# Turning the third and fourth query tile ahead of the second's scaling, and refining the softmax reciprocal in the sums' PSUM bank

## The chip, the cores and the metric

The kernel runs on one core of a Trainium2 chip. The metric is the device time of one launch, in microseconds (us), as the median of several runs. TensorE does the matrix products, VectorE (DVE in the profile), ScalarE (ACT) and GpSimd (POOL) the elementwise work, SyncE (SP) most transfers.

## What is computed

A small language-model block over 4 sequences of 512 tokens, model width 64, all in float32:

```python
h = sum(emb_table[x shifted by i, i] for i in range(5))
q, k, v = projections of layernorm(h)          # 16 query heads, one key/value head, width 64
q, k = rmsnorm(rope(q)), rmsnorm(rope(k))
mask = (cols <= rows) & (rows - cols <= 128)
h = h + (softmax(q @ k.T / 8 masked) @ v) @ wo.T
h = h + shared_mlp(layernorm(h)) + sum of the top 2 of 4 experts, weighted by a softmax
```

## The kernel before

The 4 sequences (batches) are cut into tiles of 128 tokens, so there are U = 16 tiles, four in each batch. For every tile u = 4 b + s the attention goes through these steps, each on its own engine, with semaphores between them:

- `project_q(u)` on TensorE multiplies the tile's normalised input with the query weights into the two PSUM banks `Q`.
- `turn(u)` on VectorE applies the rotary factors: three products (L769, L770, L772) out of `Q` into `t1` and `t2`. `add_turned(u)` on GpSimd (L333) adds them into `qr`.
- `square_q(u)` on ScalarE (L541), `query_sums(u)` on VectorE (L794), `root_q(u)` on ScalarE (a logarithm, L524, and an exponent, L526) and `query_root(u)` on VectorE (`refine`, L713 to L715, three small operations with both inputs in SBUF) give the inverse norm of each head. `scale_q(u)` on GpSimd (L340) applies it.
- `transpose_q(u, half)` on TensorE writes the transposed queries into `Q` (L1088), `keep_qT` on ScalarE copies them out (L555).
- `scores(u, k)` for k = 0 to 3 (L1114, L1122, L1138) fills the two banks `SS` with the scores of four heads, and `exps(u, k)` on ScalarE (L562) takes the exponential. Each waits for the other, since there is one pair of banks.
- `weigh_own` and `weigh_side` (L1145, L1156) sum the weights (`DN`) and the weighted values (`VA`, `VB`) into the three banks `O`. `near_reciprocal(u)` on ScalarE (L569, L571) takes exp(-ln(sum)) into `r0`. `divide(u)` on VectorE refines it by one Newton step (L802, L803, through the SBUF tile `nw`) and scales the values by it (L808). The sums of tile u + 1 wait for this, as the banks are the same.
- `output_T` (L1167) and `output` (L1174) project the result, `add_y` (L814) adds it to `h`.

Keys go a similar way once in a batch: `norm_scale("XT", b)` and `transpose_x("XT", b)` (L1035), `keep_xT(b)`, `project_kv(b)`, `keep_kv(b)`, `turn_keys(b)` and `scale_keys(b)` on GpSimd, `key_sums(b)` and `key_root(b)` on VectorE, `root_k(b)` on ScalarE, `transpose_k(b)` (L1053). The bank `M` is used in turn by many stages in the fixed order of `_fills()`. The feed-forward part of an earlier batch is spread over the turns in the same way; its `gate_max` (L824) reads a bank `M` that `transpose_k` fills next. GpSimd also issues the gathers of the embedding rows, four for a batch (L294), and `add_rows(b)` adds the shifted rows that SyncE has copied next to each other.

No planner orders this. Each engine has one queue, in program order, written out by hand: first a start-up sequence for tiles 0 to 2, then a loop over u ("turn u" in the text), in which the branches on u, b and s place each step. An instruction that waits holds all that stand behind it on its engine. In the kernel before, the start-up sequence of VectorE turns tile 2 after the scaling of tile 1, GpSimd issues `gather(2)` between `scale_q(2)` and `add_turned(3)` in turn 0, and the stages `XT` and `KV` of batch 1 stand in turns 0 and 1.

## Time and profile before

| what | value |
|---|---|
| time, median of 3 runs | 325.0 us (324.84 to 326.93) |
| profiled execution: time | 329.61 us |
| profiled execution: span, first to last instruction | 327.5 us |
| TensorE busy | 281.3 us |
| VectorE busy | 203.9 us |
| ScalarE busy | 156.6 us |
| GpSimd busy | 127.8 us |
| mean granted TensorE clock | 0.943 of full speed |

Busy time counts computing instructions only. TensorE's busy time includes what a lower granted clock adds to it. The profile is one execution, so steps of it are measured against its own span.

### The profile page before, as it was taken

How to read it: one execution, taken by the hardware profiler on the slowest of the kernel's cores; microseconds unless marked ns; L12 is line 12 of the kernel's file. 1: busy time of each engine (PE TensorE's matmuls, PEld its weight loads, DVE VectorE, ACT ScalarE, POOL GpSimd, SP SyncE). 2: the span in 40 equal slices, each digit the busy share in tenths (PEclk: the TensorE clock that was granted, in tenths of full speed). 3: DMA queues.
4: the chain of work that ended last, by engine and by line, in shares of the span. 5: the costliest groups of instructions: out<-in, count | busy, mean ns of one | idle time of the engine just before them, and what ended most of it. 6: DMA issues, size and time to landing. Idle time of an engine off the chain costs nothing.

```text
span 327.5 us, 7892 instructions
## 1 busy us (share of the span) xinstructions
PE 281.3 (86%) x3287; PEld 142.6 (44%) x3287; DVE 203.9 (62%) x406; ACT 156.6 (48%) x288; POOL 127.8 (39%) x119
## 2 busy tenths in 40 slices
PE   8998862298997989889989979899899988997694
PEld 2454431164534454454434455444344743335423
DVE  1275988215839677892849695969287643535724
ACT  1024541346447454756566464656566353622250
POOL 4642745517553642834422496222225400005100
PEclk9999996569999999999999999999999997997769
DMA  7402000220000212000000000000000000000000
GB/s 290 139 21 54 1 2 20 68 46 16 2 0 2 53 41 56 3 0 3 2 2 2 2 0 2 2 3 19 0 2 2 2 2 16 4 0 1 0 18 16
DMA packets 9777, 7.49 MB, mean 23 GB/s; under 512 B 8831, under 2 KB 8847, under 8 KB 9743
## 3 DMA queue, kind: packets, MB, share of 16 engines
q1 hardware_dynamic: 8831, 3.42, 3.9%
q0 software_dynamic: 768, 2.62, 2.8%
q10 hardware_dynamic: 144, 0.96, 0.8%
q8 instruction: 26, 0.43, 0.5%
q14 instruction: 8, 0.07, 0.1%
HBM read 4.90 MB, written 0.52 MB: 17 GB/s over the span
## 4 chain that ended last, share of the span: by engine, by line
PE 50%; DVE 18%; POOL 5%; issue 5%; ACT 4%; ACTq 0%; DVEq 0%; POOLq 0%
PE O L1145 11%; PE SS L1114 6%; DVE nw L803 5%; PE O L1156 5%; PE M L1167 4%; PE SS L1122 2%; PE Q L1060 2%; DVE t L769 2%; POOL qr L333 2%; PE M L1206 2%; PE Q L1193 2%; DVE o L808 2%; PE M L1174 2%; DVE nw L802 1%; DVE t L770 1%
## 5 line engine op out<-in xcount | busy, mean ns | idle before, releaser
L562 ACT ACTIVATE pT<-SS,shift 128x768 f32<-128x768 f32 x64 | 57.5, 899 | 32.2 <-PE SS L1138 31.9
L1114 PE MATMUL SS<-qT,kT 64*64 64x256 f32 x512 | 45.6, 413 | 17.7 <-ACT pT L562 16.8
L333 POOL TENSOR_TENSOR qr<-t 128x1024 f32<-128x1024 f32 x15 | 35.4, 2359 | 56.7 <-DVE t L772 56.6
L340 POOL TENSOR_TENSOR qs<-qr,qstat 128x1024 f32<-128x1024 f32 x14 | 26.7, 1910 | 59.7 <-DVE qstat L715 59.7
L814 DVE TENSOR_TENSOR h<-h,M 128x64 f32<-128x64 f32 x15 | 3.3, 221 | 52.1 <-PE M L1174 52.1
L1145 PE MATMUL O<-pT,vw 128*32 128x512 f32 x240 | 31.5, 598 | 0.0
L1114 PEld LDWEIGHTS SS<-qT,kT 64*64 64x64 f32 x512 | 14.6, 135 | 38.0 <-issue 32.9
L803 DVE SCALAR_TENSOR_TENSOR nw<-nw,r 128x512 f32<-128x512 f32 x16 | 30.1, 1880 | 0.6
L769 DVE TENSOR_TENSOR t<-Q,early 128x1024 f32<-128x1024 f32 x16 | 19.5, 1221 | 15.1 <-PE Q L1060 15.0
L1156 PE MATMUL O<-pT,vw 64*32 64x256 f32 x480 | 28.8, 388 | 0.0
L1122 PE MATMUL SS<-qT,kT 64*64 64x128 f32 x512 | 27.9, 279 | 0.0
L794 DVE TENSOR_REDUCE qstat<-qsq 128x16 f32<-128x1024 f32 x16 | 19.4, 1213 | 9.5 <-ACT qsq L541 9.4
L569 ACT ACTIVATE r<-O 128x512 f32<-128x512 f32 x15 | 9.0, 598 | 33.3 <-PE O L1156 33.3
L1122 PEld LDWEIGHTS SS<-qT,kT 64*64 64x64 f32 x512 | 21.2, 138 | 8.1 <-issue 0.9
L541 ACT ACTIVATE qsq<-qr 128x1024 f32<-128x1024 f32 x14 | 14.7, 1052 | 14.6 <-POOL qr L333 14.4
L369 POOL TENSOR_TENSOR wb<-gw,late 128x1024 f32<-128x1024 f32 x3 | 5.7, 1901 | 40.2 <-DVE gw L858 40.2
L1138 PE MATMUL SS<-far,unit_m 64*64 64x256 bf16 (+1 forms) x256 | 20.8, 285 | 0.0
L1145 PE MATMUL O<-pT,ones 128*32 128x512 f32 x120 | 16.3, 615 | 3.6 <-DVE o L808 3.6
L1156 PE MATMUL O<-pT,ones 64*32 64x256 f32 x240 | 19.1, 388 | 0.0
L808 DVE SCALAR_TENSOR_TENSOR o<-O,nw 128x1024 f32<-128x1024 f32 x15 | 18.4, 1225 | 1.1 <-PE O L1156 0.6
L1060 PE MATMUL Q<-proj,xT 64*128 64x512 f32 x64 | 18.3, 649 | 0.5 <-ACT xT L443 0.5
L294 POOL DMA_INDIRECT emb<-in_table,idx x16 | 15.5, 966 | 7.6 <-issue 3.8
(225 smaller groups left out, 512.8 us busy)
## 6 DMA issues: line engine op xcount, KB each, us to landing
early<-in_early ACTq DMA_DIRECT2D x1, 933.0 KB, 4.8
late<-in_late SPq DMA_DIRECT2D x1, 718.0 KB, 6.1
proj<-in_proj SPq DMA_DIRECT2D x1, 546.0 KB, 4.7
out_h<-h SPq DMA_DIRECT2D x4, 128.0 KB, 2.0
near<-emb SPq DMA_DIRECT2D x3, 127.0 KB
near<-emb SPq DMA_DIRECT2D x3, 126.0 KB
near<-emb SPq DMA_DIRECT2D x3, 125.0 KB
near<-emb SPq DMA_DIRECT2D x3, 124.0 KB
```

The lines of the kernel that those rows point to most:

```text
L333: pool.tensor_tensor(qr[u % 2][:, :, :], t1[u % 2][:, :, :], t2[u % 2][:, :, :], ALU.add).then_inc(s_qr, 1)
L340: pool.tensor_tensor(qs[u % 2][:, :, :], qr[u % 2][:, :, :], qstat[u % 2][:, 4, :].unsqueeze(2).broadcast_to([P, H, D]), ALU.mult).then_in ...
L562: act.activation(pT[u % 2][:, k].rearrange("p r j c -> p r (j c)"), SS[:, :, 0:J * KEYS], ACT.Exp, bias=shift[:, 1:2]).then_inc(s_p, 1)
L769: dve.tensor_tensor(t1[u % 2][:, :, :], q, cos.broadcast_to([P, H, D]), ALU.mult)
L803: link(dve.scalar_tensor_tensor(nw[:, :], nw[:, :], 2.0, r0[:, :], ALU.subtract, ALU.mult))
L808: dve.scalar_tensor_tensor(o[u % 2][:, :, :], both, -1.0, nw[:, :].unsqueeze(1).broadcast_to([P, 2, S]), ALU.mult, ALU.mult).then_inc(s_o, 1)
L1060: last = pe.matmul(to[:, r, :], xT[b % 2][rows, t * P:(t + 1) * P], pc("wq", rows), start=True, stop=True)
L1114: pe.matmul(both[cols, r, :, 0:P], keys[rows, at:at + D], qt[rows, 2 * k:2 * k + 2, :], start=True, stop=False, skip_group_check=True)
L1122: pe.matmul(both[cols, r, :, P:KEYS], keys[rows, at:at + D], qt[rows, 2 * k:2 * k + 2, seen], start=False, stop=False, skip_group_check=True)
L1138: last = pe.matmul(dst, unit_m[rows, :], src, start=False, stop=True, skip_group_check=True)
L1145: pe.matmul(sums(u, x)[32 * g:32 * g + 32, :], w, pT[u % 2][:, g].rearrange("p r j c -> p (r j) c")[:, :, 0:P], start=True, stop=False, sk ...
L1156: last = pe.matmul(sums(u, x)[32 * g:32 * g + 32, :].rearrange("p (i q) -> p i q", q=P)[:, :, seen], v, pT[u % 2][rows, g].rearrange("p r ...
```

## The change

In the start-up sequence tile 2 is turned before the key sums and the scaling of tile 1, and tile 3 is turned behind that scaling, out of turn 0; GpSimd adds tile 2 before it scales the keys, and tile 3 before the gathers of batch 2. TensorE projects tile 3 right behind the first sums of tile 0. ScalarE squares tile 2 before it copies tile 1's transposed queries, and takes its root behind the first reciprocal. The stages of batch 1 (`norm_scale`, `transpose_x`, `keep_xT`, `project_kv`, `keep_kv`, `key_sums`, the roots) move one turn or half a turn back. In `divide`, the first product of the Newton step is written into the PSUM bank of the sums instead of the SBUF tile `nw`, and the second operation reads it there. The number of instructions stays the same.

```diff
--- before.py
+++ after.py
@@ -392,8 +392,9 @@
             turn_first_keys()
             add_rows(1)
             turn_keys(0)
+            add_turned(2)
             scale_keys(0)
-            add_turned(2)
+            add_turned(3)
             pool.wait_ge(s_late, 16)
             for u in range(U):
                 b, s = u // TILES, u % TILES
@@ -409,7 +410,7 @@
                     scale_keys(b + 1)
                 elif s == 3 and b + 2 < B:
                     add_rows(b + 2)
-                if u + 3 < U:
+                if 0 < u and u + 3 < U:
                     add_turned(u + 3)
             base_steps(B - 2)
             pool.wait_ge(s_hb, 1)
@@ -590,30 +591,35 @@
             exps(0, 3)
             root_q(1)
             root_k(0)
+            square_q(2)
             keep_qT(1, 0)
             keep_qT(1, 1)
             keep_rest_kT()
             near_reciprocal(0)
-            root_x("XT", 1)
+            root_q(2)
             act.wait_ge(s_late, 16)
-            for u in range(U):
+            for u in range(1, U):
                 b, s = u // TILES, u % TILES
-                if u:
-                    exps(u, 0)
-                if u + 2 < U:
+                exps(u, 0)
+                if u + 2 < U and u != 2:
                     square_q(u + 2)
                 if 1 < u < U - 1:
                     keep_qT(u + 1, 0)
                     keep_qT(u + 1, 1)
-                if u:
-                    exps(u, 1)
-                if s == 1 and b + 1 < B:
+                if u == 2:
+                    keep_kv(1)
+                exps(u, 1)
+                if u == 1:
+                    root_x("XT", 1)
+                elif s == 1 and b + 1 < B:
                     keep_xT(b + 1)
                 elif s == 3 and b + 1 < B:
                     keep_kT(b + 1)
-                if u + 2 < U:
+                if u == 2:
+                    root_k(1)
+                elif u + 2 < U:
                     root_q(u + 2)
-                if s == 2 and b + 1 < B:
+                if s == 2 and 0 < b < B - 1:
                     root_k(b + 1)
                 elif s == 3 and b >= 1:
                     relu_first(b - 1, 1)
@@ -625,8 +631,10 @@
                     relu_first(b - 1, 2)
                 if u >= 2:
                     keep_yT(u - 2)
-                if u:
-                    exps(u, 2)
+                exps(u, 2)
+                if u == 2:
+                    square_q(4)
+                    root_q(4)
                 if s == 0 and 0 < b < B - 1:
                     root_x("XT", b + 1)
                 elif s == 2 and b >= 1:
@@ -639,7 +647,7 @@
                     near_reciprocal(u - 1)
                 if s == 0 and b >= 2:
                     relu_second(b - 2, 0)
-                elif s == 1 and b + 1 < B:
+                elif s == 1 and 0 < b < B - 1:
                     keep_kv(b + 1)
                 elif s == 2 and b >= 1:
                     keep_fxT(b - 1)
@@ -648,8 +656,9 @@
                 if u == 1:
                     keep_qT(2, 0)
                     keep_qT(2, 1)
-                if u:
-                    exps(u, 3)
+                exps(u, 3)
+                if u == 1:
+                    keep_xT(1)
                 if u == U - 1:
                     root_x("FX", B - 1, slice(0, 2))
                 if s == 0 and b >= 2:
@@ -799,8 +808,8 @@
 
             def divide(u):
                 dve.wait_ge(s_r0, u + 1)
-                link(dve.tensor_tensor(nw[:, :], sums(u, DN), r0[:, :], ALU.mult))
-                link(dve.scalar_tensor_tensor(nw[:, :], nw[:, :], 2.0, r0[:, :], ALU.subtract, ALU.mult))
+                link(dve.tensor_tensor(sums(u, DN), sums(u, DN), r0[:, :], ALU.mult))
+                link(dve.scalar_tensor_tensor(nw[:, :], sums(u, DN), 2.0, r0[:, :], ALU.subtract, ALU.mult))
                 dve.wait_ge(s_pv, u + 1)
                 if u >= 2:
                     dve.wait_ge(s_mp, fill_no("yT", u - 2))
@@ -908,21 +917,28 @@
             turn(1)
             query_sums(1)
             add_early(1)
+            turn(2)
             key_sums(0)
             query_root(1)
             scale_early(1)
             key_root(0)
-            turn(2)
+            turn(3)
+            query_sums(2)
             dve.wait_ge(s_plus, 4)
             centre(1)
             deviation()
-            norm_scale("XT", 1)
+            query_root(2)
             for u in range(U):
                 b, s = u // TILES, u % TILES
                 if s == 3 and b >= 1:
                     gate_max(b - 1)
-                if u + 2 < U:
+                if u == 2:
+                    key_sums(1)
+                    key_root(1)
+                if 0 < u < U - 2:
                     query_sums(u + 2)
+                if u == 1:
+                    norm_scale("XT", 1)
                 if s == 0 and 0 < b < B - 1:
                     dve.wait_ge(s_plus, 4 * (b + 1))
                     centre(b + 1)
@@ -930,9 +946,9 @@
                 elif s == 1 and b >= 2:
                     gate_ranks(b - 2)
                     gate_weights(b - 2)
-                elif s == 2 and b + 1 < B:
+                elif s == 2 and 0 < b < B - 1:
                     key_sums(b + 1)
-                if u + 2 < U:
+                if 0 < u < U - 2:
                     query_root(u + 2)
                 if s == 2 and b >= 2:
                     add_shared(b - 2)
@@ -942,7 +958,7 @@
                     join_experts(0)
                     join_experts(1)
                     finish(b - 2)
-                if s == 2 and b + 1 < B:
+                if s == 2 and 0 < b < B - 1:
                     key_root(b + 1)
                 if u >= 2:
                     add_y(u - 2)
@@ -956,7 +972,7 @@
                     norm_scale("FX", b - 1)
                 elif s == 3 and b >= 1:
                     gate_probabilities(b - 1)
-                if u + 3 < U:
+                if 0 < u and u + 3 < U:
                     turn(u + 3)
                 if u == U - 1:
                     settled(U - 3)
@@ -1267,35 +1283,41 @@
             weigh_own(0, DN)
             weigh_own(0, VA)
             weigh_own(0, VB)
-            transpose_early(1, 0)
-            transpose_early(1, 1)
             weigh_side(0, DN, 0).then_inc(s_side, 1)
             weigh_side(0, VA, 1).then_inc(s_side, 1)
             weigh_side(0, VB, 0).then_inc(s_side, 1)
             pe.wait_ge(s_side, 1)
             weigh_side(0, DN, 1).then_inc(s_dn, 1)
-            transpose_k(0)
+            pe.wait_ge(s_qT, 2)
+            pe.wait_ge(s_qread, 3)
+            project_q(3).then_inc(s_q, 1)
+            transpose_early(1, 0)
+            transpose_early(1, 1)
             pe.wait_ge(s_side, 2)
             weigh_side(0, VA, 0).then_inc(s_side, 1)
             pe.wait_ge(s_side, 3)
             weigh_side(0, VB, 1).then_inc(s_pv, 1)
-            for u in range(U):
+            transpose_k(0)
+            for u in range(1, U):
                 b, s = u // TILES, u % TILES
-                if u:
-                    scores(u, 0)
+                scores(u, 0)
                 if 1 < u < U - 1:
                     pe.wait_ge(s_qs, u)
-                    pe.wait_ge(s_qread, min(u + 3, U))
+                    pe.wait_ge(s_qread, 4 if u == 2 else min(u + 3, U))
                     transpose_q(u + 1, 0)
                     transpose_q(u + 1, 1)
-                if s == 1 and b + 1 < B:
+                if u == 2:
+                    was_read("XT", 1)
+                    pe.wait_ge(s_qT, 8)
+                    project_q(4).then_inc(s_q, 1)
+                    project_kv(1)
+                if s == 1 and 0 < b < B - 1:
                     transpose_x("XT", b + 1)
                 elif s == 2 and b >= 2:
                     third(b - 2, 0)
                 elif s == 3 and b + 1 < B:
                     transpose_k(b + 1)
-                if u:
-                    scores(u, 1)
+                scores(u, 1)
                 if s == 0 and b >= 2:
                     pe.wait_ge(s_qT, 2 * u + 4)
                     first_pair(b - 2, 1)
@@ -1317,8 +1339,7 @@
                     if u == 2:
                         pe.wait_ge(s_late, 16)
                     output_T(u - 2)
-                if u:
-                    scores(u, 2)
+                scores(u, 2)
                 if u >= 2:
                     weigh_own(u - 1, VB)
                     weigh_side(u - 1, DN, 0).then_inc(s_side, 1)
@@ -1329,8 +1350,8 @@
                     if (u + 3) % TILES == 0:
                         was_read("XT", (u + 3) // TILES)
                     pe.wait_ge(s_qT, 2 * u + 4)
-                    if u == 0:
-                        pe.wait_ge(s_qread, 3)
+                    if u == 2:
+                        pe.wait_ge(s_qread, 5)
                     if s == 0 and b >= 2:
                         was_read("F4", b - 2)
                     elif s == 2 and b >= 2:
@@ -1344,7 +1365,7 @@
                     weigh_side(u - 1, DN, 1).then_inc(s_dn, 1)
                 if s == 0 and b >= 2:
                     second(b - 2, 0)
-                elif s == 1 and b + 1 < B:
+                elif s == 1 and 0 < b < B - 1:
                     project_kv(b + 1)
                 elif s == 2 and b >= 1:
                     transpose_x("FX", b - 1)
@@ -1355,12 +1376,9 @@
                     pe.wait_ge(s_qread, 4)
                     transpose_q(2, 0)
                     transpose_q(2, 1)
-                if u:
-                    scores(u, 3)
+                scores(u, 3)
                 if u == 1:
-                    was_read("XT", 1)
-                    pe.wait_ge(s_qT, 6)
-                    project_q(4).then_inc(s_q, 1)
+                    transpose_x("XT", 1)
                 if u >= 2:
                     pe.wait_ge(s_side, 4 * u - 2)
                     weigh_side(u - 1, VA, 0).then_inc(s_side, 1)
```

## Rows read from the trace of the kernel before

**Rows 1.** The page: busy time by engine, and TensorE's granted clock in 40 slices.

```profile
PE 281.3 (86%) x3287; PEld 142.6 (44%) x3287; DVE 203.9 (62%) x406; ACT 156.6 (48%) x288; POOL 127.8 (39%) x119
...
PE   8998862298997989889989979899899988997694
...
PEclk9999996569999999999999999999999997997769
```

**Rows 2.** Waits, 34 to 64 us: who waited for whom, us, times, longest.

```profile
PE SS L1114 <- ACT pT L562: 11.2, 2, 9.4
...
PE M L1035 <- DVE xn L724: 3.3, 1, 3.3
```

**Rows 3.** Timeline, 36 to 64 us: start, us, what, idle before and releaser.

```profile
36.03 1.13 PE L1060 MATMUL Q<-proj,xT 64*128 64x512 f32 x4
...
41.88 1.23 DVE L769 TENSOR_TENSOR t<-Q,early 128x1024 f32<-128x1024 f32 x1
...
44.65 2.36 DVE L706 SCALAR_TENSOR_TENSOR xc<-stat,h 128x256 f32<-128x256 f32 x1
...
51.04 0.31 ACT L524 ACTIVATE qstat<-qstat,early 128x16 f32<-128x16 f32 x1 [1.60 <-DVE qstat L794]
...
54.41 0.99 POOL L294 DMA_INDIRECT emb<-in_table,idx  x1
...
55.19 0.69 DVE L803 SCALAR_TENSOR_TENSOR nw<-nw,r 128x512 f32<-128x512 f32 x1
...
59.20 2.36 POOL L333 TENSOR_TENSOR qr<-t 128x1024 f32<-128x1024 f32 x1
...
61.59 1.06 ACT L541 ACTIVATE qsq<-qr 128x1024 f32<-128x1024 f32 x1 [9.20 <-POOL qr L333]
...
63.58 1.13 PE L1114 MATMUL SS<-qT,kT 64*64 64x256 f32 x8 [9.36 <-ACT pT L562]
```

**Rows 4.** Windows: busy us (count) by engine, granted clock, DMA.

```profile
50.00:51.00 1.00, 0.59 (x4) 0.35 (x4) 1.00 (x1) 0.00 (x0) 0.00 (x0) 0.97 0.00 0
...
71.00:72.00 1.00, 1.00 (x4) 0.37 (x4) 0.00 (x0) 0.88 (x1) 0.00 (x0) 0.79 0.18 41
```

**Rows 5.** The chain that ended last, 84 to 91 us.

```profile
84.21 1.23 DVE t L769
...
86.64 0.61 DVE nw L802
...
87.27 2.37 DVE nw L803
...
89.66 1.24 DVE o L808
```

**Rows 6.** GpSimd's timeline at 86 us; all 16 of L803 (ns min/median/max).

```profile
86.72 2.36 POOL L333 TENSOR_TENSOR qr<-t 128x1024 f32<-128x1024 f32 x1 [2.18 <-DVE t L772]
...
L803 DVE SCALAR_TENSOR_TENSOR nw<-nw,r x16: 691/2353/2642, 55.2 to 295.1; 128x512 f32<-128x512 f32 x16
```

**Rows 7.** Waits, 85 to 285 us.

```profile
PE SS L1114 <- ACT pT L562: 5.2, 7, 1.0
...
PE O L1145 <- DVE o L808: 3.6, 4, 1.2
...
PE M L1053 <- DVE ge L824: 3.3, 2, 1.7
```

**Rows 8.** TensorE's timeline, 67 to 92 us.

```profile
67.27 1.97 PE L1088 MATMUL Q<-early,qs 128*128 128x128 f32 x8
...
74.87 1.06 PE L1088 MATMUL Q<-early,qs 128*128 128x128 f32 x8 [1.70 <-DVE t L772]
...
76.78 1.07 PE L1145 MATMUL O<-pT,ones 128*32 128x512 f32 x8
...
91.03 1.07 PE L1145 MATMUL O<-pT,ones 128*32 128x512 f32 x8 [0.58 <-DVE o L808]
```

**Rows 9.** The page, costliest groups: busy us, mean ns of one, idle before.

```profile
L340 POOL TENSOR_TENSOR qs<-qr,qstat 128x1024 f32<-128x1024 f32 x14 | 26.7, 1910 | 59.7 <-DVE qstat L715 59.7
...
L794 DVE TENSOR_REDUCE qstat<-qsq 128x16 f32<-128x1024 f32 x16 | 19.4, 1213 | 9.5 <-ACT qsq L541 9.4
```

## The prediction

> **What bounds the kernel now.** I read the page first: TensorE is busy for 86% of the span, more than any other engine, and its digits stand at 8 and 9 but for slices 6 to 9, where they fall to 2 and then 0 and the granted clock reads 5 to 6 tenths [rows 1]. So there are two questions: what happens in that hole (about 46 to 74 us), and what still holds TensorE up in the regular turns behind it, where it is nearly full. Every microsecond of TensorE idle counts there; idle time elsewhere doesn't.
>
> The waits of the hole say that TensorE sat for 11.2 us in two waits on ScalarE's exponentials and for 3.3 us on the normalised input of batch 1 [rows 2]. The timeline shows why the exponential was late: it was not slow, it stood behind `square_q(3)`, which had waited 9.20 us for GpSimd's `add_turned(3)`; and that add started only at 59.20, because the four gathers of batch 2 (first one at 54.41) were queued ahead of it [rows 3]. So one GpSimd queue order made TensorE idle until 63.58 (9.36 us). The 3.3 us have a like cause: `centre(1)` and `norm_scale("XT", 1)` stand on VectorE before tile 2's sums, and `centre`'s second operation took 2.36 us (the DVE row at 44.65 [rows 3]), beside GpSimd's add of tile 2, as long as that add itself. The idle time also cost clock: granted 0.97 in 50 to 51 us, and back up only in 71 to 72 us (0.79) [rows 4], low for some 20.7 us in between.
>
> In the regular turns, the chain of waits repeats one pattern: projection ends, VectorE turns the queries (L769 to L772), refines the reciprocal (L802, L803), scales the output (L808), and TensorE's sums (L1145) follow [rows 5]. L803 takes 2.37 us there, but 0.69 us at 55.19, where GpSimd's engine was not computing [rows 3]. The same form, so the 1.68 us are waiting: GpSimd's add starts at 86.72 and ends at 89.08 [rows 6], and L803 ends 0.56 us after it. L802, which reads one operand from PSUM, took 0.61 us in that chain though most of it overlapped the add [rows 5, 6]. Over the 16 executions the longer form rules: the median is 2.35 and the least 0.69 us [rows 6]; asked by stretch, the same view has 4 short ones, the first and three of the last. From 85 us on, though, TensorE's waits that end with this divide are only 3.6 us (4 times, for `o`) and 3.3 us (twice, where `transpose_k` needs the bank that `gate_max` empties right behind the divide) [rows 7].
>
> **The change part by part.** *Refinement from the bank.* L802 now writes its product back into the bank of the sums, L803 reads that bank and `r0`. It then has one SBUF tensor, like L802 before, so I take 0.7 us for it: 12 executions by 1.66 us, 20 us off VectorE's busy time. L802's write into PSUM has no row: no VectorE operation of this kernel writes there. From below it could be some hundredths quicker; from above I allow a doubling to 1.3 us, since it reads and writes one bank. I take 0.7 (nearest row L802 itself). What TensorE gets of 1.66 us is at most what it waited: 3.6 us in four waits for `o`, the longest 1.2, and 3.3 in two at `transpose_k` [rows 7]. The first wait for `o` (0.58 us at 91.03 [rows 8]) I count below; the other five are 6.9 - 0.6 = 6.3 us, and each of them is no longer than 1.7. Next late behind them is nothing within the turn: TensorE's other idle times there (5.2 us on the exponentials) come from its own scores through ScalarE [rows 7], and stay. With the doubled write 1.06 us would be left for each, and the five would give 5.0 us.
>
> Beside this row the Trainium skill, "SBUF — State Buffer", section "Who interferes with whom", says that a VectorE instruction with two SBUF inputs contends with a GpSimd instruction that reads SBUF, and one with at most one SBUF input does not; by that rule, the trace agrees (2.37 against 0.61). A rule that speaks against the change is in "VectorE: DVE Perf Modes", section on the TRN2 errata: a PSUM source has a fixed 120 cycles where an SBUF source has 58, an estimate of 0.07 us more for each of two operations; by it each divide would gain 1.5 rather than 1.66 us, and the five waits above would give 6.0 rather than 6.3 us.
>
> *Tiles 2 and 3 turned early.* `turn(2)` goes ahead of `key_sums(0)`, `query_root(1)` and `scale_early(1)`; it began at 41.88, and can now begin when its projection ends, 36.03 + 1.13 = 37.2 [rows 3]; it takes 2.4 us (84.21 to L802's start at 86.64 [rows 5]), so to 39.6. GpSimd's `add_turned(2)` goes ahead of `scale_keys(0)`: about 40.4 to 42.8. What this delays: the small refinements of VectorE read two SBUF tensors and meet that add, as `centre` did at 44.65, so `query_root(1)` ends near 43.3, `scale_early(1)` near 45, and tile 1's transposes and scores come about 3 us later than before. That is covered, since tile 1's second exponential had waited until about 62.6, behind the square at 61.59 [rows 3]. Then `turn(3)` (its projection moved up to about 42 to 43, needing only tile 0's transposes read) runs 45.4 to 47.8, and `add_turned(3)`, now ahead of the gathers, 47.8 to 50.2. That is 9.0 us earlier than 59.20 [rows 3].
>
> *What is late next.* ScalarE's order in turn 1 is `exps(1,0)`, `square_q(3)`, `exps(1,1)`, `root_x`, `root_q(3)`, `exps(1,2)`. `root_q(3)` waits for VectorE's `query_sums(3)`, behind `query_root(2)` (about 52.0) and `divide(0)` (0.61 + 0.7 + 1.24 = 2.6 [rows 5], to 54.6): the sums take 1.21 [rows 9], the logarithm and exponent 0.6 (0.31 for the first [rows 3], the second less), so `exps(1,2)` starts at about 56.3, and the last two units of tile 1's scores hang on it. In the meantime GpSimd scales tile 2 (1.91 [rows 9], from 52.0) and then issues the four gathers (54.41 to 59.20, 4.8 us [rows 3]), which now stand ahead of `scale_q(3)`: 58.8 to 60.7. SyncE's near-row transfers of batch 2 follow the gathers at nearly the same time as before, and their reader `add_rows(2)` stands a turn and a half behind on GpSimd. At full clock tile 3's transposes run 60.9 to 62.0; two copies of ScalarE, and then, moved here, `project_q(4)`, `project_kv(1)` and a unit of scores (1.1 + 1.2 + 1.0) put the sums of tile 1 at 66.4, against 76.78 [rows 8]: 10.4 us gained. From there on to tile 2's sums it was 91.03 - 76.78 = 14.25 us [rows 8]; the root of tile 4 and batch 1's keys now wait for each other on VectorE and ScalarE (`keep_kv(1)`, `root_k(1)`, `root_q(4)`), but one divide is 1.66 us shorter: 13.5 us, to 79.9. That is 11.1 us at full clock.
>
> *The clock.* It is not going to be full, I think. It fell after a stretch in which TensorE had worked little, and in the new order TensorE does small bursts from 45.5 to 57 us, some 5 us of work in 12. Eight transposes took 1.97 us at the low level (1.2 GHz) and 1.06 at the high one (2.4 GHz) [rows 8]. Low from 51 to about 70 us, the bursts on the path (scores 1,3 and 2,0, transposes, projection, keys and values, scores 2,1: 6.4 us at full clock) cost as much again, less some 1.5 us that falls into waits: 4.9 us, so tile 1's sums come at 71.3. The stretch to tile 2's sums takes 13.9 us, as its start is still slowed, which gives 85.2: 5.8 us earlier than 91.03.
>
> *Stages of batch 1 later.* `norm_scale("XT", 1)`, its transpose, `keep_xT(1)` and `project_kv(1)` leave the place where TensorE waited 3.3 us, and go behind tile 1's scores; the cost is in the path above. The work itself is the same. The tail (after 260 us) changes only by the divide, whose last executions were already 0.69 us: nothing.
>
> Sum: 5.8 + 6.3 = 12.1 us. The profiled execution has a span of 327.5 us and a time of 329.6; the median of the three runs is 325.0, 1.4% less, and I take the 12 us off that too: 313.
>
> **The rivals.** (A) *Full clock*: the bursts of 45 to 57 us are enough to keep it up. For it: idle times of 1.7 us (before the transposes at 74.87 [rows 8]) left it up. Against: 5 of 12 us busy. 11.1 + 6.3 = 17.4, which gives 307.6. (B) *The divide gives nothing*: writing and reading one bank costs as much as the wait did, or the add still blocks L803, so the change doesn't do what it says there. 5.8 alone: 319. Against it is L802's own row. (C) *New waits eat the early gain*: ScalarE behind `root_q(3)`, and VectorE's small operations each meeting GpSimd adds that now come denser; tile 2's sums are then only 1.5 us earlier: 325 - 1.5 - 6.3 = 317. Its limit is that the chains above have each resource in its place; I see 2 to 3 us more, not 4.3. (D) *The other side*: the clock falls at 51 us and doesn't come back, because turns 1 to 3 have too many short waits. At the low level each microsecond costs 0.5 us of full-clock work. TensorE's work from 51 us to tile 2's sums is, by my count of its blocks, about 20 us, so a low clock throughout would put them at 51 + 2 x 20 = 91, no gain. Then 6.3 us are left, which another 12.6 us of low clock use up: from 91 + 12.6 = 104 us on it decides for slower, and low until 112 us would give 329. Against it: the clock came back in the trace after 8 us of nearly full work, and turn 2 has that.
>
> **How the numbers follow.** The forecast 0.5 (313, its own range 310 to 316), A 0.2 (307.6), B 0.12 (319), C 0.13 (317), D 0.05. A range of 306 to 319 leaves out D and part of B. What this kernel's measurement can tell from no change is about 1%, 3.3 us: all but D lie beyond it on the fast side, and D is split between no change and slower.
>
> **What would show it.** L803 at about 0.7 us in all 16, L802 at 0.7 to 0.8, VectorE's busy time near 184 us. No idle before L1145 in turns 3 to 6, and none or 0.1 us at `transpose_k`. `add_turned(3)` starting near 48 us, TensorE's longest wait in 40 to 75 us under 3 us, tile 2's sums at 80 to 86 us. The granted clock between 50 and 72 us decides between forecast and A. Wrong would be: L802 above 2 us, tile 2's sums past 89 us, or new TensorE waits behind 90 us that take the 6.3 us back.

## The result, and the profile after

| what | before | after |
|---|---|---|
| median, runs shown first | 325.97 us (4 runs, 324.84 to 328.04) | 314.47 us (4 runs, 312.13 to 315.41) |
| profiled execution: time, span | 329.61, 327.5 us | 312.13, 310.2 us |
| tile 1's, tile 2's sums begin | 76.78, 91.03 us | 65.58, 79.01 us |
| last output product begins, and from there to the end | 297.10, 30.4 us | 281.28, 28.9 us |

The ratio is 0.963, with a 95% interval of 0.955 to 0.971: 3.7% faster, 11.5 us by the medians, where 313.0 us had been forecast (306 to 319). The spans of the two profiled executions differ by more, 17.3 us, as the one of before is the slowest of its kernel and the one of after the fastest. Executions of one kernel differ by up to 2% here; the medians are of all executions, while ratios and their intervals leave out those more than 1.5% above the fastest of their kernel, and a single profile can stand at either end.

The page of after, busy time by engine, TensorE's slices and its granted clock (to be read against [rows 1]):

```profile
PE 276.4 (89%) x3287; PEld 141.1 (45%) x3287; DVE 184.9 (60%) x406; ACT 156.0 (50%) x288; POOL 126.5 (41%) x119
...
PE   8998975798789889999899979998998988997695
...
PEclk9999996899999999999999999999999999997895
```

VectorE lost 19.0 us of busy time; no engine's number of instructions changed. TensorE's digits in the hole are now 7, 5, 7 where they were 6, 2, 2 (the prediction's "and then 0" misread [rows 1]), and its clock shows a 6 and an 8 where it had 6, 5, 6.

Waits of the hole, 36 to 76 us, in the kernel after (who waited for whom: us in total, times, longest). The first line answers to the 11.2 us of [rows 2]; the second, for tile 1's scaled queries, was 1.0 us before:

```profile
PE SS L1130 <- ACT pT L563: 4.0, 5, 1.4
...
PE SS L1097 <- DVE qs L795: 1.7, 1, 1.7
```

Timeline of after, the steps that answer to [rows 3]. (L778 is the turn's first product, L722 the first small refinement, L333 the add of tile 3, L542 its square, L294 the first gather, L812 the second step of `divide(0)`, L525 the root of tile 3, L1104 its transposes.)

```profile
37.20 1.23 DVE L778 TENSOR_TENSOR t<-Q,early 128x1024 f32<-128x1024 f32 x1 [0.24 <-PE Q L1076]
...
40.80 1.87 DVE L722 TENSOR_TENSOR qstat<-qstat 128x16 f32<-128x16 f32 x1
...
47.37 2.35 POOL L333 TENSOR_TENSOR qr<-t 128x1024 f32<-128x1024 f32 x1 [1.15 <-DVE t L781]
...
49.80 1.05 ACT L542 ACTIVATE qsq<-qr 128x1024 f32<-128x1024 f32 x1
...
52.06 0.69 DVE L812 SCALAR_TENSOR_TENSOR nw<-O,r 128x512 f32<-128x512 f32 x1
...
53.61 0.99 POOL L294 DMA_INDIRECT emb<-in_table,idx  x1
...
55.17 0.31 ACT L525 ACTIVATE qstat<-qstat,early 128x16 f32<-128x16 f32 x1 [2.09 <-DVE qstat L803]
...
60.45 1.09 PE L1104 MATMUL Q<-early,qs 128*128 128x128 f32 x8 [0.82 <-POOL qs L340]
```

`turn(2)` began at 37.20 instead of 41.88, the add of tile 3 at 47.37 instead of 59.20, its square at 49.80 instead of 61.59 [rows 3]. The two new waits are where they were looked for: ScalarE 2.09 us in `root_q(3)` behind `divide(0)` and the sums, and TensorE 0.82 us for the queries that GpSimd scales behind its gathers. The small refinement L722 (16 numbers a partition) took 1.87 us, as it met GpSimd's add.

The clock, in windows of after (columns as in [rows 4]; the granted clock is the third value from the end):

```profile
48.00:52.00 4.00, 2.33 (x38) 1.19 (x28) 3.83 (x9) 3.02 (x7) 2.17 (x2) 0.66 0.00 0
52.00:56.00 4.00, 3.19 (x27) 2.54 (x28) 3.83 (x9) 1.85 (x6) 3.39 (x3) 0.50 0.15 45
56.00:60.00 4.00, 2.94 (x47) 1.78 (x45) 0.83 (x5) 3.20 (x6) 3.52 (x3) 0.98 0.44 123
```

It fell as expected, to the lower of its two levels (0.50), but for 7 us and not 20: it was at the high level again by 57 us. The divide in turn 2 of after, from the timeline, with GpSimd's add beside it, against [rows 5, 6]:

```profile
76.19 0.69 DVE L811 TENSOR_TENSOR O<-O,r 128x512 f32<-128x512 f32 x1
...
76.89 2.37 POOL L333 TENSOR_TENSOR qr<-t 128x1024 f32<-128x1024 f32 x1
76.91 0.69 DVE L812 SCALAR_TENSOR_TENSOR nw<-O,r 128x512 f32<-128x512 f32 x1
...
77.64 1.22 DVE L817 SCALAR_TENSOR_TENSOR o<-O,nw 128x1024 f32<-128x1024 f32 x1
```

and all executions of that form of L812 (ns, least/median/most; the last tile's has another bank and took 691):

```profile
L812 DVE SCALAR_TENSOR_TENSOR nw<-O,r x15: 691/692/693, 52.1 to 268.9; 128x512 f32<-128x512 f32 x15
```

L812 is 0.69 us every time, beside an add that held its forerunner for 1.68 us. The product written into the bank (L811) takes 0.69 us as well, 681 to 714 ns in its 15 executions, where the one written into SBUF (L802 before) took 669 to 715. TensorE's idle places in the regular turns of after (its timeline), against [rows 7, 8]:

```profile
65.58 1.06 PE L1161 MATMUL O<-pT,ones 128*32 128x512 f32 x8
...
79.01 1.07 PE L1161 MATMUL O<-pT,ones 128*32 128x512 f32 x8 [0.17 <-DVE o L817]
...
82.74 1.09 PE L1183 MATMUL M<-o,late 128*64 128x128 f32 x16 [1.81 <-ACT kT L479]
...
109.97 1.09 PE L1183 MATMUL M<-o,late 128*64 128x128 f32 x16 [1.22 <-ACT xT L440]
```

The waits for the divide are gone, all but 0.17 us. In turns 3 and 5 another has come in their place: the output projection (L1183) wants bank M, and ScalarE has not copied the keys (L479) or the input (L440) of the next batch out of it. The chain that ended last shows what held ScalarE: the add on GpSimd ends, the square starts at 106.52, the copies of the queries, the second exponential, and only then the copy of M at 109.34:

```profile
107.48 1.07 ACT qT L556 x2
108.55 0.79 ACT pT L563
109.34 0.50 ACT xT L440
109.84 0.14 issue
109.97 0.29 PE M L1183
```

### The profile page after: what moved, and what is told of

It reads as the page before. It is cut to its first block, busy times and chain, and to the rows that moved or that the text cites. A ratio compares the mean times of both kernels' runs of the same rounds, so it can differ in the third digit from the quotient of the medians.

```text
span 310.2 us, 7894 instructions
## 1 busy us (share of the span) xinstructions
PE 276.4 (89%) x3287; PEld 141.1 (45%) x3287; DVE 184.9 (60%) x406; ACT 156.0 (50%) x288; POOL 126.5 (41%) x119
## 4 chain that ended last, share of the span: by engine, by line
PE 48%; DVE 5%; ACT 5%; issue 4%; POOL 3%; ACTq 0%; DVEq 0%; POOLq 0%
PE O L1161 9%; PE SS L1130 6%; PE O L1172 5%; PE M L1183 4%; PE SS L1138 2%; PE M L1222 2%; ACT qT L556 2%; PE Q L1076 2%; PE Q L1209 2%; PE M L1190 1%; PE Q L1240 1%; POOL base L374 1%; PE SS L1154 1%; ACT pT L563 1%; PE O L1240 1%
## 5 line engine op out<-in xcount | busy, mean ns | idle before, releaser
L333 POOL TENSOR_TENSOR qr<-t 128x1024 f32<-128x1024 f32 x15 | 35.7, 2383 | 52.1 <-DVE t L781 52.0
L803 DVE TENSOR_REDUCE qstat<-qsq 128x16 f32<-128x1024 f32 x16 | 19.5, 1217 | 16.2 <-ACT qsq L542 16.2
L778 DVE TENSOR_TENSOR t<-Q,early 128x1024 f32<-128x1024 f32 x16 | 19.5, 1221 | 14.0 <-PE Q L1076 13.9
L1183 PEld LDWEIGHTS M<-o,late 128*64 128x64 f32 x240 | 12.9, 136 | 15.4 <-issue 15.4
L1183 PE MATMUL M<-o,late 128*64 128x128 f32 x240 | 16.4, 279 | 3.1 <-ACT kT L479 1.8
L294 POOL DMA_INDIRECT emb<-in_table,idx x16 | 15.5, 970 | 7.8 <-issue 3.8
L542 ACT ACTIVATE qsq<-qr 128x1024 f32<-128x1024 f32 x14 | 14.7, 1052 | 5.8 <-POOL qr L333 5.6
```

The source lines that it names most:

```text
L333: pool.tensor_tensor(qr[u % 2][:, :, :], t1[u % 2][:, :, :], t2[u % 2][:, :, :], ALU.add).then_inc(s_qr, 1)
L778: dve.tensor_tensor(t1[u % 2][:, :, :], q, cos.broadcast_to([P, H, D]), ALU.mult)
L803: dve.reduce_sum(st[:, 0, :], qsq[u % 2][:, :, :], AX.X).then_inc(s_qask, 1)
L1183: last = pe.matmul(bk[D * a:D * a + D, 0:P], wo[:, a, i, :], o[u % 2][:, a, i * P:(i + 1) * P], start=(i == 0), stop=(i == 3), skip_group_ ...
```

## The experiments

They ran in three groups, each beside the kernel before on one chip. "Ratio" is to it, with the 95% interval. The last column is of one profiled execution each: when tile 2's sums begin, from there to tile 14's sums, and from there to the end, in us.

| kernel | median us (lowest to highest) | before | ratio | tile 2's sums, to tile 14's, to the end |
|---|---|---|---|---|
| bank only | 324.8 (323.25 to 326.33) | 328.14 | 0.991 [0.984, 0.998] | 89.96, 181.1, 50.3 |
| order only | 318.68 (315.05 to 319.4) | 328.14 | 0.970 [0.962, 0.978] | 81.63, 184.8, 51.1 |
| gathers behind | 323.21 (321.84 to 324.83) | 328.14 | 0.987 [0.980, 0.994] | 86.20, 184.9, 51.8 |
| changed, again | 313.52 (310.48 to 316.52) | 328.14 | 0.949 [0.940, 0.959] | 84.19, 182.5, 47.8 |
| copies first | 315.83 (311.11 to 319.44) | 328.0 | 0.957 [0.948, 0.965] | 79.02, 183.5, 51.0 |
| filled turns 1 and 2 | 314.06 (310.96 to 316.27) | 328.0 | 0.955 [0.949, 0.961] | 80.78, 182.5, 51.1 |
| gathers later | 312.74 (309.81 to 315.75) | 328.0 | 0.952 [0.946, 0.958] | 80.05, 182.6, 51.1 |
| these three | 317.14 (315.27 to 317.77) | 328.0 | 0.968 [0.963, 0.973] | 80.39, 182.1, 51.1 |
| copies first, turns 3 and 5 | 312.21 (308.04 to 313.92) | 327.67 | 0.952 [0.946, 0.959] | 79.50, 178.2, 50.3 |
| filled tail | 309.81 (308.54 to 316.25) | 327.67 | 0.948 [0.942, 0.954] | 79.00, 182.5, 46.6 |
| combined | 307.3 (305.32 to 308.23) | 327.67 | 0.939 [0.934, 0.944] | 79.15, 179.7, 46.6 |
| changed, third | 314.99 (310.5 to 317.0) | 327.67 | 0.954 [0.947, 0.961] | 80.04, 182.6, 51.1 |

For the kernel before and the changed one, profiled first, the last column would read 91.03, 184.4, 52.1 and 79.01, 181.0, 50.2. The middle number repeats well: from tile 2's sums on, every turn took the same time to some hundredths of a microsecond in the three profiles of the changed kernel, unless a short stretch (3 to 4 us) of low clock fell into it. Turn 3 of the changed kernel took 14.68 us without one and 16.24 with one (granted 0.50 from 89 to 93 us in the second profile): 1.6 us. Every profile here has one such stretch between tile 2's and tile 14's sums, but for those of the changed kernel profiled first, of "these three" and of "copies first, turns 3 and 5".

**The two parts alone.** The kernel before with the bank alone:

```diff
-link(dve.tensor_tensor(nw[:, :], sums(u, DN), r0[:, :], ALU.mult))
-link(dve.scalar_tensor_tensor(nw[:, :], nw[:, :], 2.0, r0[:, :], ALU.subtract, ALU.mult))
+link(dve.tensor_tensor(sums(u, DN), sums(u, DN), r0[:, :], ALU.mult))
+link(dve.scalar_tensor_tensor(nw[:, :], sums(u, DN), 2.0, r0[:, :], ALU.subtract, ALU.mult))
```

> The kernel before with the refinement in the sums' bank alone; all orders as before. The theory of the prediction: each long L803 (12 of 16) loses 1.66 us, TensorE gains its waits on the divide, 6.9 us with the first one at 91 us, and the hole at 46 to 74 us stays as it is (divide(0) is short there already): 318 to 320 us, ratio about 0.98, VectorE busy 184 us. Its rival, new waits behind it (GpSimd's add, then the square and the copies of ScalarE, which hold bank M): only about 5 us, and idle before the output projection in turns with keep_kT or keep_xT. If the bank gave nothing: 326.

Measured: 3.3 us by the medians, less than the 6 to 8 of the theory and the 5 of its rival; it is under 2%, and its interval excludes no change by little. The turns say more. From tile 1's sums to tile 14's this kernel took 194.7 us where the one before took 198.7, or 4.4 us less with the low clock that fell into one turn of each taken off (1.2 us before, 1.6 here): the rival's size. TensorE's timeline of this kernel has the hole unchanged and the rival's wait at the same two places, 0.25 and 1.24 us:

```profile
63.54 1.13 PE L1114 MATMUL SS<-qT,kT 64*64 64x256 f32 x8 [9.32 <-ACT pT L562]
...
92.14 1.09 PE L1167 MATMUL M<-o,late 128*64 128x128 f32 x16 [0.25 <-ACT kT L478]
...
119.38 1.09 PE L1167 MATMUL M<-o,late 128*64 128x128 f32 x16 [1.24 <-ACT xT L439]
```

The changed kernel with the two lines of `divide` as they were before:

> The changed kernel with the refinement through SBUF as before; only the orders changed. Theory: the hole shrinks by about 11 us (to the sums of tile 2) and the waits on the divide come back: L803 at about 2.35 us in most turns, TensorE waiting for it 6 to 7 us in all; 314 to 316 us. If the clock in the hole is what varies between executions, this one should stand between 313 and 320. If the two parts were not additive (the new order having removed the waits on the divide too), it would equal the changed kernel.

Measured: 9.5 us less than before, and 3.7 to 5.2 us more than the changed kernel. The two parts alone give 12.8 us, together 14.6 us on the same chip; the difference is inside the spread. A wait in the trace looks like its place, and isn't. In the new order GpSimd's add of tile 5 follows close behind its keys (77.33), so L812 met its whole length and TensorE waited 2.36 us for the output of tile 1, where the kernel before had waited 0.58 [rows 8] and the changed one 0.17:

```profile
77.33 2.89 DVE L812 SCALAR_TENSOR_TENSOR nw<-nw,r 128x512 f32<-128x512 f32 x1
...
77.33 2.35 POOL L333 TENSOR_TENSOR qr<-t 128x1024 f32<-128x1024 f32 x1
...
81.63 1.93 PE L1161 MATMUL O<-pT,ones 128*32 128x512 f32 x8 [2.36 <-DVE o L817]
```

But the changed kernel, which gets past this place, then waits 1.81 us for bank M at 82.74, where this one has no wait. From tile 1's sums to tile 14's it took 194.4 us against 200.4 here, 4.4 us less once the 1.6 us of this execution's low clock (81 to 85 us) are taken off. So the bank is worth the same 4.4 us in the old order and in the new: the parts add up.

**Only GpSimd's queue.** The kernel before, turn 0 alone:

```diff
-if s == 0 and b + 2 < B:
+if s == 0 and 0 < b and b + 2 < B:
     gather(b + 2)
...
 add_turned(u + 3)
+if u == 0:
+    gather(2)
```

> The kernel before, in which only the four gathers of batch 2 go behind add_turned(3) in turn 0 (nothing else moved). If the queue of GpSimd alone made the hole, add_turned(3) starts 4.8 us earlier (54.4 for 59.2), and the time falls by 4 to 6 us, to about 320; the rest of the early gain then belongs to turning tiles 2 and 3 ahead. If SyncE's transfers of batch 2, which now start 2.4 us later, mattered, it would gain less than 3 us.

Measured: 4.9 us (under 2%, with an interval that excludes no change), half of what the whole reordering brings. The add of tile 3 starts at 54.41, 4.8 us earlier than at 59.20 [rows 3], and TensorE's wait is 4.78 us instead of 9.36. The queue order made half of the hole; the other half goes with the rest of the reordering, in which tiles 2 and 3 are turned earlier (no run separates its steps further).

```profile
54.41 2.34 POOL L333 TENSOR_TENSOR qr<-t 128x1024 f32<-128x1024 f32 x1 [0.37 <-DVE t L774]
...
58.77 1.13 PE L1116 MATMUL SS<-qT,kT 64*64 64x256 f32 x8 [4.78 <-ACT pT L564]
```

**The clock of the hole.** The changed kernel ran two more times.

> The changed kernel once more, on the same chip as the three partial ones: 313 to 315 us by its four earlier executions. If the parts add up, before minus this equals the gains of the bank alone and of the order alone together, within 2 us.

> The changed kernel a third time, as the measure for the three beside it: 313 to 315 us, executions between 310.5 and 316.5; tile 2's sums at 79 us where the clock falls early and returns early, at about 84 us where it falls late.

Medians 313.52 and 314.99 us. Tile 2's sums came at 84.19 us in the profiled execution of the first and at 80.04 in that of the second, against 79.01: no instruction differs, only where the clock was low (49 to 56, 58.5 to 72 and 51 to 61 us). Windows of the first (columns as above), where it fell at 58.5 us, just as TensorE's path became dense, and was back only by 72:

```profile
56.00:60.00 4.00, 2.55 (x36) 1.73 (x40) 1.20 (x5) 3.26 (x6) 3.37 (x4) 0.81 0.45 127
60.00:64.00 4.00, 3.19 (x26) 2.37 (x20) 0.00 (x0) 2.09 (x3) 0.77 (x1) 0.50 0.09 28
68.00:72.00 4.00, 4.00 (x32) 1.32 (x32) 2.90 (x4) 1.94 (x5) 3.81 (x4) 0.50 0.27 58
72.00:76.00 4.00, 4.00 (x68) 1.79 (x60) 1.12 (x3) 1.60 (x3) 1.82 (x3) 0.98 0.24 54
```

To hold the clock up, the next one put 8 extra products into bank M while it is free (their results are not used). In turn 1 there are 2 behind `scores(1, 0)`, 1 behind `scores(1, 1)` and 3 behind the transposes of tile 2; in turn 2, 1 behind `scores(2, 0)` and 1 behind the transposes of tile 3.

```diff
+def fill_m(past, count):
+    was_read(*past)
+    for _ in range(count):
+        pe.matmul(M[0:D, :], ones[:, :], warm[:, :], start=True, stop=True)
...
 scores(u, 0)
+if u == 1:
+    fill_m(("KT", 0), 2)
+elif u == 2:
+    fill_m(("XT", 1), 1)
...
```

> The changed kernel with 8 extra products of ones into the free bank M in TensorE's idle places of turns 1 and 2 (0.59 us each at full clock; results unused). Theory of the clock: what differs between executions of the changed kernel (tile 2's sums at 79.0 or 84.2 us) is when the clock falls in the half-idle stretch of 45 to 62 us; filled, it stays up, the sums of tile 2 come at 79 to 80 us in every execution, median about 311 and the spread of the executions below 3 us. Rival: the clock falls all the same, the products take twice as long and stand on the path: 3 to 5 us slower than the changed kernel.

Measured: 314.06 us with a spread of 5.3, neither. The clock did stay at 1.00 from 48 us on, until 259 us. But in this execution it had fallen at 44 to 48 us, ahead of the fillers (the first at 49.53), and tile 2's sums came at 80.78, later than the 79.01 and 80.04 us of two executions without fillers (the third had 84.19). The extra work cost about what the full clock saved.

```profile
44.00:48.00 4.00, 3.80 (x28) 2.07 (x28) 3.93 (x9) 1.19 (x2) 1.58 (x3) 0.57 0.00 0
48.00:52.00 4.00, 3.39 (x39) 1.55 (x43) 3.83 (x9) 3.82 (x8) 2.17 (x2) 1.00 0.00 0
```

**The new wait for bank M.** The changed kernel with ScalarE's copies ahead of the square:

```diff
 exps(u, 0)
+if u > 1 and s == 1 and b + 1 < B:
+    keep_xT(b + 1)
+elif s == 3 and b + 1 < B:
+    keep_kT(b + 1)
 square_q(u + 2)
...
-elif s == 1 and b + 1 < B:      # behind exps(u, 1)
-    keep_xT(b + 1)
-elif s == 3 and b + 1 < B:
-    keep_kT(b + 1)
```

> The changed kernel, in which ScalarE copies bank M out (keep_kT in turns 3, 7, 11, keep_xT in turns 5, 9) ahead of the square instead of behind the second exponential. Theory of the new wait: behind the divide, the output projection waited 1.81 us (turn 3) and 1.22 us (turn 5) for these two copies, since ScalarE stood in the square behind GpSimd's add; with the copies in ScalarE's own idle time both go, and the second exponential is next: 2.7 us less than the changed kernel, about 311. Rival: the limit is the chain add, square, copies of qT, second exponential; then the waits only change their name to that exponential and nothing is gained (313.5).

Measured: 315.83 us, no gain, and yet the theory's wait was real. In the trace both waits at L1183 are gone and the transpose of FX (L1051) starts at 126.66 instead of 129.45 us, the 2.8 us expected. They are lost again behind the copies of turns 7, 9 and 11: 1.3, 2.7 and 1.3 us. There TensorE's transposes come later than the square could start, so ScalarE now waits for them ahead of the square (0.74 us), and the copies of the queries, for which TensorE waits, are late by as much (0.35 us became 1.69). A wait of 2.63 us in turn 10, in place of 1.62, was followed by a fall of the clock, which is 1.6 of those 2.7 us; the kernel with the bank alone has such a fall at the same step behind a wait of 1.63 us, so the longer wait need not be its cause.

Turn 7 in the timeline of this kernel:

```profile
132.42 0.60 ACT L479 ACTIVATE kT<-M 128x512 f32<-128x512 f32 x1 [0.74 <-PE M L1069]
132.91 1.05 ACT L542 ACTIVATE qsq<-qr 128x1024 f32<-128x1024 f32 x1
...
134.99 1.13 PE L1209 MATMUL Q<-fxT,proj 64*128 64x512 f32 x4 [1.69 <-ACT qT L556]
```

So the same edit in turns 3 and 5 alone (`if u == 5: keep_xT(b + 1)`, `elif u == 3: keep_kT(b + 1)`, the others left behind the exponential):

> The changed kernel with ScalarE's copies of bank M ahead of the square in turns 3 and 5 alone; in turns 7, 9 and 11 as they were. By the traces so far the early copies gained 2.8 us in turns 3 and 5 (transpose of FX at 126.7 for 129.5 us) and lost it again in turns 7 to 11. Theory: 2.8 us less than the changed kernel and nothing given back: about 311 where the changed kernel gives 313.5. Rival: the loss in the later turns is not from the order but from the phase (a clock fall at 184 us in that execution): then this one loses as well.

Measured: 312.21 against 314.99 us of the changed kernel beside it, 2.8 us by the medians, though the intervals of the two ratios overlap almost wholly. The turns carry the reading: from tile 2's sums to tile 14's it took 178.2 us against 181.0 of the changed kernel, neither with a fall of the clock, 1.5 us less in turn 3, 1.3 in turn 5 and nothing elsewhere. The rival, a matter of phase, falls: the later wait is 0.35 us again.

```profile
82.75 0.66 PE L1134 MATMUL SS<-qT,kT 64*64 64x256 f32 x8 [0.30 <-ACT pT L563]
...
134.13 1.13 PE L1213 MATMUL Q<-fxT,proj 64*128 64x512 f32 x4 [0.35 <-ACT qT L556]
```

**The gathers behind `scale_q(3)`.** In the changed kernel, `gather(2)` moved from turn 0 to turn 1, behind `scale_q(3)`:

> The changed kernel with batch 2's gathers behind scale_q(3) instead of ahead of it. Theory: the gathers are what is late in front of tile 3's transposes (TensorE waited 0.82 us there); scale_q(3) starts at about 57 instead of 58.5, the 0.82 us go, under 1 us in all; GpSimd's idle time of 60 to 66 us takes the gathers. Rival: SyncE's transfers of batch 2 start some 6 us later and its rows come late for add_rows(2) and the mean of batch 2 in turn 4: then a new wait on VectorE at about 93 us, and no gain or a loss.

Measured: 312.74 us. Neither theory can be told from no change by that (the changed kernel gave 313.5 and 315.0). `scale_q(3)` starts at 57.35 us instead of 58.85 in the third profile of the changed kernel, which had the clock low in the same place, but TensorE's transposes of tile 3 start at 61.28 against 61.27, without a wait in either, and tile 2's sums at 80.05 against 80.04: in such an execution the edit gains nothing. The rival's new wait on VectorE isn't there. And the three edits (copies first everywhere, fillers, gathers) in one:

> The three edits together (copies first, filled idle time, later gathers). If the theories hold: 309 to 310 us, the fastest of all, with tile 2's sums at 78 us and no wait at the output projection in turns 3 and 5. If the fill costs path time: 313 or more.

317.14 us, slower than the changed kernel, clear of the intervals of its two repeats. Its profile has no fall of the clock from 36 to 292 us, and still loses 1.3, 1.3 and 1.3 us behind the copies of turns 7, 9 and 11. So that loss comes from the early copies and not from the clock. It is more than their gain of 2.8 us; tile 2's sums came at 80.39 us with the clock up throughout, so the fillers have a price too; and the tail took 51.1 us.

**The tail.** The changed kernel with three extra products of ones each ahead of the last output projection and of the last transpose, into the bank that this step overwrites:

```diff
 second(f - 1, 0)
+fill_home("yT", n, 3)
 output_T(n)
...
+fill_home("FXb", f, 3)
 transpose_x("FXb", f, range(2, TILES))
```

> The changed kernel with three extra products of ones (0.59 us each) ahead of the last output_T and three ahead of the last transpose, into the bank that the next step fills anyway (results overwritten). Theory: the other part of the spread between executions is the clock in the last 30 us (from the last tile's output product to the end 28.9 us in one execution, 26.5 in another of the same kernel); with TensorE's two idle places filled the clock stays up and the stretch takes 26 to 27 us each time: 312 us, and a smaller spread. Rival: the later small stages let it fall anyway, or the extra products stand in the way: no change or 1 us more.

Measured: 309.81 against 314.99 us beside it, 5.2 us by the medians, though one of its six executions was at 316.25 and the intervals of the ratios overlap. From the first product of tile 14's sums to the end it took 46.6 us (261.52 to 308.1) where the changed kernel took 50.2, 47.8 and 51.1 in its three profiles, so the tail accounts for 1.2 to 4.5 us. The combined kernel below has the same 46.6; no profile without these fillers is under 47.8. The windows of this kernel:

```profile
282.00:290.00 8.00, 8.00 (x54) 5.19 (x53) 4.70 (x15) 1.46 (x4) 5.93 (x7) 1.00 0.00 1
290.00:298.00 8.00, 7.48 (x32) 3.22 (x31) 6.81 (x24) 4.56 (x10) 0.60 (x1) 1.00 0.07 18
298.00:306.00 8.00, 5.88 (x30) 3.41 (x28) 4.07 (x11) 1.13 (x2) 0.00 (x0) 1.00 0.00 0
```

and the same of the changed kernel, which had the clock low for a part of each:

```profile
282.00:290.00 8.00, 6.15 (x44) 4.37 (x40) 3.80 (x11) 1.46 (x4) 6.24 (x7) 0.82 0.01 3
290.00:298.00 8.00, 7.48 (x28) 3.40 (x26) 6.33 (x25) 4.48 (x9) 0.00 (x0) 0.79 0.06 16
298.00:306.00 8.00, 8.00 (x32) 5.18 (x30) 2.23 (x4) 1.39 (x3) 0.00 (x0) 0.74 0.00 0
```

**The best of them.** Copies first in turns 3 and 5, gathers later, filled tail:

> Copies first in turns 3 and 5, batch 2's gathers behind scale_q(3), and the filled places of the tail. If the gains add up: 2.8 + 0.8 + 1.5 = 5 us less than the changed kernel, about 308 to 309; faster than both kernels. If the clock's fall in 45 to 62 us dominates, no more than 3.

Measured: 307.3 us, 7.7 us less than the changed kernel beside it and 6.1% less than before, faster than both, with an interval clear of that of the changed kernel beside it. Its executions spread over 2.9 us (305.32 to 308.23) where the changed kernel's beside it spread over 6.5. It is more than the 5 us expected, as far as the trace shows because the tail took 46.6 us, 4.5 less than in the third profile of the changed kernel, where 1.5 had been counted. The clock was low from 255 to 260 us, ahead of the tail's first filler, and then up until 303 us:

```profile
span 305.5 us, 7918 instructions
...
PEclk9999987799999999999999999999999997999998
```

## Why the prediction was right

*The time.* 313.0 forecast, 314.47 measured, and 313.52 and 314.99 in two repeats: inside the range, and 12.1 us forecast against 11.5, 14.6 and 12.7 by the medians. But two of its terms were off, in opposite directions: the early one too small and the bank's too large. That the total fits within 1.5 us is in part luck.

*The bank.* Right on the operation: the second step at 0.69 us in all executions (L812, before L803), VectorE busy 184.9 us for the 184 forecast, the write into PSUM at L802's old price. The 0.07 us more that the prediction estimated for a source in PSUM is not there, 692 ns against 691 from SBUF (and L802 had read PSUM all along, so it could only have come once in a divide). The term of 6.3 us behind tile 2's sums was too large. From there to the last output product it took 206.1 us before and 202.3 after: 3.8 us. The step that failed is "Next late behind them is nothing within the turn". The divide's five waits did go. Then 1.81 and 1.22 us came back at the output projection, 0.35 us each in turns 7 and 11 (the two waits for `qT`, 136.44 and 200.24 us), and 0.24 us at the first transpose of FX (L1051, 129.45 us), 4.0 us in all. The prediction had named this as a sign of being wrong ("new TensorE waits behind 90 us that take the 6.3 us back"), and for 4.0 of the 6.3 us it came. That leaves 2.3; the other 1.5 are mostly the clock, which the execution of before had low from 272 to 276 us (granted 0.60) and that of after did not. Of the 4.0 us, the kernel with the bank alone has 2.4 (0.25, 1.24, 0.24, 0.35 and 0.35); the other 1.6, at the first output projection, appear only together with the new order. ScalarE's copies in turns 3 and 5 were where most of this loss sat: with them moved, 2.8 us came back in the turns.

*The hole.* The steps up to tile 1's sums came out within a microsecond of the full-clock count: the add of tile 3 at 47.4 for 47.8, its transposes at 60.45 for 60.9, the sums at 65.58 for 66.4, tile 2's at 79.01 for 79.9. The forecast was the low-clock case, 85.2. Here the clock was low as early as expected, from 49 us, but for 7 us; the step that failed is "Low from 51 to about 70 us". It was low while TensorE waited anyway, for ScalarE's exponentials (1.40 and 1.09 us) that stood behind VectorE's steps (turn 1, 49 to 56 us), so it cost next to nothing. In another execution it fell at 58.5 and tile 2's sums came 5.2 us later (84.19); in a third it was low from 51 to 61 and they came 1.0 us later. Rival and forecast had it between them: 79.9 and 85.2 were both right, each for some executions. The early term is therefore 5.8 us forecast, 12.0, 6.8 and 11.0 measured in the three profiles, each against the one profile of before.

*Why the medians gained less than the terms of the profile.* The two profiles differ by 12.0 us up to tile 2's sums, 3.8 to the last output product and 1.5 in the tail, for which the prediction had put nothing. But the profiled execution of before stands 3.6 us above its median, that of after 2.3 below. In the three profiles of the changed kernel what varies is the clock: tile 2's sums by 5.2 us, the stretch from tile 14's sums to the end by 3.3.

*Readings.* Besides the digits of [rows 1], the prediction calls the add of tile 3 "9.0 us earlier", from its new end to its old start; from start to start its own numbers give 11.4, and 11.8 were measured. L802's 0.61 us is its piece of the chain; the operation takes 0.68. The sum moves by less than 0.1 us with these.

*The rivals.* A (full clock, 307.6) described the path up to tile 2's sums rightly, but no execution of the changed kernel reached its time (the fastest of 14 took 310.48 us): it too counted the bank's 6.3 us whole. B fell: L812 is short. C's wait behind `root_q(3)` is there (2.09 us of ScalarE) and had been counted. D did not occur in any profiled execution.

*Where the gain sat.* Half of the reordering's came from the gathers' place in GpSimd's queue alone (4.9 of 9.5 us). The prediction had named that queue as the cause of the whole hole; the rest goes with the order of the other steps.

## What to carry to other kernels

Shortening one side of a wait gives its length only until the next claimant of the same bank or queue: ask for every step behind it which buffer it writes, and who empties that buffer and after what. An early copy helps in the turns where its engine idles and costs in those where its input is late, so place it turn by turn. Where a clock fall costs several microseconds, its cost depends on whether the engine was on the path just then; a few useless products in idle places of the tail were followed by a full clock there in both kernels that had them, while the same products on a denser stretch brought nothing. Where executions differ by more than the change is worth, compare a stretch between two fixed steps of the traces, and look where the clock was low in each.

## What the runs showed of the hardware

- A VectorE operation with one operand in PSUM ran its 0.69 us through a GpSimd add that held the same operation with two SBUF operands for 1.68 us, and even one of 16 numbers a partition for 1.7 (L722 took 1.87 us there and 0.17 at 50.83).
- A product written into the bank that it reads took 0.69 us (681 to 714 ns), into SBUF 0.68 (669 to 715). No run compares other shapes.
- The granted clock of one kernel fell at 49, 51 and 58.5 us in three executions with equal instruction streams, and came back after 7, 10 and 14 us. The place where it falls was not settled by any experiment here; that it moves tile 2's sums by 5.2 us is seen in the traces, not forced by an edit.
- A stretch of 3 to 4 us at the low clock in a turn where TensorE is nearly full made that turn 1.6 us longer (16.24 against 14.68 us).
